# Attention scores computed as two row tiles of 64 contraction rows, in place of one product of 128 rows for each batch element

## The diff under test

The 128 contraction rows are cut into two row tiles of 64 rows, r = 0 and 1. The 8 head pairs fall 4 to each tile, so `qd` needs only 4 column blocks (`QUAR`) and a product is 64 rows by 256 columns. Row tile r writes bank r of the slot: 256 columns of the first batch element of the pair and then 256 of the second. A pair has four fp32 products in place of two, in the order r0 of both batch elements and then r1 of both, and all of them are issued at the place of `S` 0; at the place of `S` 1 TensorE issues nothing. The masks follow the new layout: self-attention adds two products of 64 rows by 512 columns, one in each row tile, and cross-attention four of one row by 256 columns. The builders of `qd` on VectorE and GpSimd write half as many elements. `W` reads the head pairs from their new places.

```diff
-        qd = sbs("qd", [P, HALF, T])
+        qd = sbs("qd", [P, QUAR, T])
...
-                    sp.dma_start(qd[k % 2][r, j, c], qt[k % 2][r, c]).then_inc(qd_in[k % 2].sem, 16)
+                    sp.dma_start(qd[k % 2][r, j % QUAR, c], qt[k % 2][r, c]).then_inc(qd_in[k % 2].sem, 16)
...
-                dve.tensor_tensor(out=qd[k % 2][:, :, c], in0=qt[k % 2][:, c].unsqueeze(1).broadcast_to([P, HALF, P]),
-                                 in1=col_of[:, :].unsqueeze(2).broadcast_to([P, HALF, P]), op=MUL)\
+                dve.tensor_tensor(out=qd[k % 2][:, :, c], in0=qt[k % 2][:, c].unsqueeze(1).broadcast_to([P, QUAR, P]),
+                                 in1=col_of[:, :].unsqueeze(2).broadcast_to([P, QUAR, P]), op=MUL)\
...
-                b = 2 * i + c
-                dst = psS[n % NSLOT][:, 512 * c:512 * c + 512]
-                last = pe.matmul(dst, kst[k % 2][:, b, :, :].rearrange("p g k -> p (g k)"),
-                                 qd[k % 2][:, :, S * b:S * b + S], start=True, stop=a > 1)
+                if c == 1:
+                    return
+                slot, last = psS[n % NSLOT], None
+                for r in range(2):
+                    for e in range(2):
+                        b = 2 * i + e
+                        rows = slice(64 * r, 64 * r + 64)
+                        last = pe.matmul(slot[:, 512 * r + 256 * e:512 * r + 256 * e + 256],
+                                         kst[k % 2][rows, b, :, :].rearrange("p g k -> p (g k)"),
+                                         qd[k % 2][rows, :, S * b:S * b + S], start=e == 0, stop=a > 1 and e == 1,
+                                         skip_group_check=True)
+                        if a > 1 and e == 1:
+                            last.then_inc(scored.sem, 1)
                 if a == 0:
-                    last = pe.matmul(dst, eye_bf[:, :, :].rearrange("p g k -> p (g k)"),
-                                     mask_t[:, :].unsqueeze(1).broadcast_to([S, HALF, S]), start=False, stop=True)
+                    for r in range(2):
+                        rows = slice(64 * r, 64 * r + 64)
+                        pe.matmul(slot[:, 512 * r:512 * r + 512], eye_bf[rows, :, :].rearrange("p g k -> p (g k)"),
+                                  mask_t[rows, :].unsqueeze(1).broadcast_to([S, HALF, S]), start=False, stop=True,
+                                  skip_group_check=True).then_inc(scored.sem, 1)
                 if a == 1:
-                    last = pe.matmul(dst, pm_bias[s][:, b, :, :].rearrange("p g k -> p (g k)"), ones_row[:, :],
-                                     start=False, stop=True)
-                last.then_inc(scored.sem, 1)
+                    for r in range(2):
+                        for e in range(2):
+                            last = pe.matmul(slot[:, 512 * r + 256 * e:512 * r + 256 * e + 256],
+                                             pm_bias[s][:, 2 * i + e, :, :].rearrange("p g k -> p (g k)"),
+                                             ones_row[:, 0:256], start=False, stop=True, skip_group_check=True)
+                        last.then_inc(scored.sem, 1)
...
                 for c in range(2):
                     for t in range(NJJ):
-                        last = pe.matmul(psS[n % NSLOT][:, VB * c + 36 * t:VB * c + 36 * t + 36],
+                        o = VB * (t // 2) + 36 * (2 * c + t % 2)
+                        last = pe.matmul(psS[n % NSLOT][:, o:o + 36],
                                          pr[:, n % 2, c, P * t:P * t + P],
-                                         vb[k % 3][:, 2 * i + c, :, 2 * t:2 * t + 2, :]
+                                         vb[k % 3][:, 2 * i + t // 2, :, 4 * c + 2 * (t % 2):4 * c + 2 * (t % 2) + 2, :]
                                          .rearrange("p g j v -> p g (j v)"), start=True, stop=True)
```

More of the change, by code:

```diff
@@ L22 @@
 HALF = H // 2
+QUAR = HALF // 2
 NJJ = HALF // 2
@@ L43 @@
 POOL_CST = 8 + NS + 3 + 4 + 2 * 3 + 4 + 4 + 2 + 2
-DVE_CST = 23 + NA + 1
+DVE_CST = 26 + NA + 1
 GENERAL = [f"G{i}" for i in range(7 - 2 * NSLOT)]
@@ L283, in build @@
         ones = sb("ones", [P, P])
-        eye_bf = sb("eye_bf", [S, 2, S], BF16)
+        eye_bf = sb("eye_bf", [P, 2, S], BF16)
         ones_row = sb("ones_row", [1, T], BF16)
@@ L299, in build @@
         by_8 = sb("by_8", [P, H])
-        col_of = sb("col_of", [P, HALF])
+        col_of = sb("col_of", [P, QUAR])
         bv_col, bv = sb("bv_col", [P, NA]), sb("bv", [P, NA, D])
@@ L320, in build @@
         q_diag = sb("q_diag", [S, S])
-        mask_t = sb("mask_t", [S, S], BF16)
+        mask_t = sb("mask_t", [P, S], BF16)
         q_any = sb("q_any", [P, T])
@@ L616, in spread_ @@
                 pool.wait_ge(*done(it, scored, 2 * NPAIR * (k - 1)))
-                pool.tensor_tensor(out=qd[k % 2][:, :, c], in0=qt[k % 2][:, c].unsqueeze(1).broadcast_to([P, HALF, P]),
-                                 in1=col_of[:, :].unsqueeze(2).broadcast_to([P, HALF, P]), op=MUL)\
+                pool.tensor_tensor(out=qd[k % 2][:, :, c], in0=qt[k % 2][:, c].unsqueeze(1).broadcast_to([P, QUAR, P]),
+                                 in1=col_of[:, :].unsqueeze(2).broadcast_to([P, QUAR, P]), op=MUL)\
                     .then_inc(qd_second.sem, 1)
@@ L777, in _ @@
             dve.wait_ge(pool_cst.sem, POOL_CST)
-            for gg in range(2):
-                dve.tensor_copy(eye_bf[:, gg, :], ident[0:S, 0:S]).then_inc(dve_cst.sem, 1)
+            for half in (slice(0, S), slice(S, P)):
+                for gg in range(2):
+                    dve.tensor_copy(eye_bf[half, gg, :], ident[half, half]).then_inc(dve_cst.sem, 1)
             dve.tensor_copy(perm_q.rearrange("p (j g d) -> p g j d", g=2, d=DK),
@@ L788, in _ @@
                 .then_inc(dve_cst.sem, 1)
-            dve.tensor_reduce(col_of[:, :], by_8[:, :].rearrange("p (j g) -> p j g", g=2), axis=AX.X, op=ADD)\
+            dve.tensor_reduce(col_of[:, :], by_8[:, :].rearrange("p (r j g) -> p j r g", r=2, g=2), axis=AX.XY, op=ADD)\
                 .then_inc(dve_cst.sem, 1)
@@ L793, in _ @@
             dve.tensor_scalar(m_open[:, :], m_int[:, :], 0.0, None, ALU.not_equal).then_inc(dve_cst.sem, 1)
-            dve.wait_ge(dve_cst.sem, 9)
+            dve.wait_ge(dve_cst.sem, 11)
             dve.tensor_reduce(q_open[:, :], m_open[:, :], axis=AX.X, op=ALU.max).then_inc(dve_cst.sem, 1)
-            dve.wait_ge(dve_cst.sem, 10)
+            dve.wait_ge(dve_cst.sem, 12)
             dve.tensor_scalar(q_diag[:, :], ident[0:S, 0:S], q_open[:, 0:1], None, MUL).then_inc(dve_cst.sem, 1)
@@ L805, in _ @@
             dve.wait_ge(pe_cst.sem, 1)
-            dve.tensor_scalar(mask_t[:, :], psG[0:S, 0:S], 1.0, -MASKED, SUB, MUL).then_inc(dve_cst.sem, 1)
+            for half in (slice(0, S), slice(S, P)):
+                dve.tensor_scalar(mask_t[half, :], psG[0:S, 0:S], 1.0, -MASKED, SUB, MUL).then_inc(dve_cst.sem, 1)
             dve.wait_ge(pe_cst.sem, 3)
@@ L1092, in _ @@
             uses = step_uses
-            pe.wait_ge(dve_cst.sem, 11)
+            pe.wait_ge(dve_cst.sem, 13)
             pe.wait_ge(pool_cst.sem, POOL_CST)
@@ L1100, in _ @@
                 .then_inc(pe_cst.sem, 1)
-            pe.wait_ge(dve_cst.sem, 20)
+            pe.wait_ge(dve_cst.sem, 23)
             pe.matmul(psG[:, :], perm_o, raw[:, 2, :, :].rearrange("p a n -> p (a n)"), start=True, stop=True)\
```

## The computation

```python
H, DK = 16, 8                                    # heads, features of a head
scores = jnp.einsum('bhqd,bhkd->bhqk', q, k) / math.sqrt(D_K)      # per batch element 16 x 64 x 64
scores = jnp.where(mask == 0, NEG, scores)       # self-attention and cross-attention only
attn = jax.nn.softmax(scores, axis=-1)
out = jnp.einsum('bhqk,bhkd->bhqd', attn, v)
```

## Where the time went without the edit

| what | value |
|---|---|
| time, median of 3 (lowest, highest) | 1521.37 us (1520.53, 1522.27) |
| profiled execution, its span | 1515.0 us |
| PE matmul busy | 1303.5 us, 86% |
| VectorE busy | 913.4 us, 60% |
| ScalarE / GpSimd busy | 498.9 us, 33% / 314.6 us, 21% |
| L1174 (score products), PE busy | 330.8 us in 512 records, 733 ns each |
| chain that ended last, by engine | PE 57%, DVE 20%, issue 14% |
| granted clock in six stretches of 30 us from 950 to 1130 us | 0.94, 0.83, 0.89, 0.77, 1.00, 0.89 |

### One profiled run, no edit

One profiled execution on the slowest core, in us unless ns is written; L12 is line 12 of the kernel. 1 busy time (PEld: TensorE's weight loads), 2 busy tenths in 40 slices (PEclk: granted clock), 3 DMA queues, 4 the chain that ended last, 5 costly groups with the idle time before them and its releaser, 6 DMA issues.

```text
span 1515.0 us, 20694 instructions
## 1 busy us (share of the span) xinstructions
PE 1303.5 (86%) x6063; PEld 771.2 (51%) x6063; DVE 913.4 (60%) x2528; ACT 498.9 (33%) x879; POOL 314.6 (21%) x292
## 2 busy tenths in 40 slices
PE   1889988988898897888988998898889999788898
PEld 0444455555554454554654445545555445545566
DVE  1566656775567636876566555676556654577653
ACT  0333233334342233333433223333434213333252
POOL 4123222110123213111022222211112321221100
PEclk9999798899999779898999669888999967989899
DMA  4100001000100001000000000100010000010000
GB/s 131 36 8 4 4 8 32 8 8 1 37 8 4 5 1 35 12 8 1 15 23 8 4 4 8 32 8 8 1 37 8 4 4 1 12 28 15 1 1 14
DMA packets 33896, 22.17 MB, mean 15 GB/s; under 512 B 9200, under 2 KB 29424, under 8 KB 33776
## 3 DMA queue, kind: packets, MB, share of 16 engines
q1 hardware_dynamic: 33776, 20.70, 5.3%
HBM read 11.51 MB, written 2.36 MB: 9 GB/s over the span
## 4 chain that ended last, share of the span: by engine, by line
PE 57%; DVE 20%; issue 14%; POOL 3%; SPq 2%; ACT 2%; DMA 1%; DVEq 0%; POOLq 0%; ACTq 0%
PE psS L1174 13%; PE psS L1205 10%; DVE rmax L924 4%; PE psS L1263 4%; PE psS L1193 4%; PE psS L1269 4%; DVE tr L919 3%; PE psT L1217 3%; PE psG L1149 2%; PE psS L1244 2%; PE psG L1226 2%; DVE on L954 2%; PE psT L1188 2%; PE psS L1180 2%; DVE rd L949 2%
## 5 line engine op out<-in xcount | busy, mean ns | idle before, releaser
L1174 PE MATMUL psS<-qd,kst 128*128 128x512 f32 x512 | 330.8, 733 | 16.4 <-DVE qd L932 6.3
L1205 PEld LDWEIGHTS psS<-vb,pr 128*128 128x128 f32 x2048 | 270.7, 210 | 51.5 <-issue 28.2
L625 POOL TENSOR_TENSOR dd<-heads_eq,m 64x512 bf16<-64x512 bf16 x128 | 132.6, 1036 | 758.6 <-DVE m L942 758.6
L919 DVE STREAM_TRANSPOSE tr<-psS 128x512 f32<-128x512 f32 x256 | 183.2, 716 | 157.4 <-PE psS L1180 71.8
L1205 PE MATMUL psS<-vb,pr 128*128 128x36 f32 x2048 | 272.5, 293 | 4.0 <-ACT pr L711 3.8
L722 ACT ACTIVATE o<-psT 64x128 f32<-64x128 f32 x256 | 68.8, 269 | 500.3 <-PE psT L1217 497.2
L924 DVE TENSOR_REDUCE rmax<-tr 128x32 f32<-128x1024 f32 x128 | 156.1, 1220 | 4.4
L711 ACT ACTIVATE pr<-psS 128x1024 f32<-128x1024 f32 x128 | 131.1, 1025 | 27.0 <-PE psS L1193 25.0
L1069 DVE SCALAR_TENSOR_TENSOR acc<-psS,wsel,acc 128x128 f32<-128x128 f32 x252 | 70.8, 344 | 103.1 <-PE psS L1269 103.0
L1269 PEld LDWEIGHTS psS<-e,eht 128*128 128x128 f32 x1008 | 120.9, 193 | 22.6 <-issue 21.0
L1174 PEld LDWEIGHTS psS<-qd,kst 128*128 128x128 f32 x512 | 90.3, 219 | 65.3 <-issue 50.7
(11 more groups left out here) (171 smaller groups left out, 1421.4 us busy)
## 6 DMA issues: line engine op xcount, KB each, us to landing
qd<-qt SPq DMA_DIRECT2D x160, 32.0 KB, 2.0
xt<-in_x SPq DMA_DIRECT2D x9, 256.0 KB, 3.1
ct<-in_ctx SPq DMA_DIRECT2D x9, 256.0 KB, 3.4
pm_int<-in_mask_Bx1x1xS_if SPq DMA_DIRECT2D x9, 256.0 KB, 3.6
out<-acc SPq DMA_DIRECT2D x9, 256.0 KB, 2.3
qd<-qt SPq DMA_DIRECT2D x96, 16.0 KB, 1.8
e<-in_L_ffn_fw SPq DMA_DIRECT2D x1, 1024.0 KB, 5.8
w<-in_L_xattn_ff_w SPq DMA_DIRECT2D x2, 256.0 KB, 5.0
```

What stands on the lines that cost most here:

```text
L625: pool.tensor_tensor(out=dd[:, n % 2, :].rearrange("p (c q) -> p c q", q=32), in0=heads_eq[:, :].unsqueeze(2).broadcast_to([64, 16, 32]), ...
L919: dve.transpose(tr[:, 512 * c:512 * c + 512], psS[n % NSLOT][:, 512 * c:512 * c + 512])\
L1174: last = pe.matmul(dst, kst[k % 2][:, b, :, :].rearrange("p g k -> p (g k)"), qd[k % 2][:, :, S * b:S * b + S], start=True, stop=a > 1)
L1205: last = pe.matmul(psS[n % NSLOT][:, VB * c + 36 * t:VB * c + 36 * t + 36], pr[:, n % 2, c, P * t:P * t + P], vb[k % 3][:, 2 * i + c, :, 2 ...
```

## Forecast, written ahead of the run

It took TensorE's period T, S0, O, H, S1, W as the bound, with round trips for the normalized output and the exponential. Terms -15, -65, +65, -4 and +5 us sum to -14 us: 1507 us, range 1475 to 1540.

## Timing with the edit

Change in run time: +5.6%.

The changed kernel takes 1611.17 us (median; 1600.41 to 1618.16) against 1521.82 us before, taken again beside it. The ratio is 1.0556 with a 95% interval of 1.0492 to 1.062: it is slower by 5.6%. The prediction was 1507 us, range 1475 to 1540, so the time is far outside, on the side to which it gave 0.32.

What follows compares the result with a forecast made beforehand.

Steps and rivals of the forecast that it cites:

- the side to which it gave 0.32: Whole kernel: the changed kernel is slower than before, chance 0.32, against faster 0.56 and the same 0.12.
- the overlap of neighbouring products: Score products on TensorE: only tile 0's last pass meets tile 1's first, about 30 us, half reaching the path: -15 us.
- the longer `S0` fills the waits of `O` and `T`: TensorE, `S1` moved ahead of `O`: nearly all of 48.1 us and the 22.6 us for the maxima go, -65 us.
- `W` loses its cover: TensorE before `W`: without `S1`, 0.8 to 1.6 us exposed in most pairs at full clock, few at lower: +65 us.
- VectorE has the scores sooner: VectorE's row maxima: scores arrive earlier, so the 22.6 us wait for the maxima goes, within the -65 us.
- the `qd` builds: Building of `qd`: smaller builds save time, -4 us.
- more records and tile switches: Score products on TensorE: four more records and tile switches cost +5 us.
- The counter case: No products overlap, `W`'s wait also exposed in slow stretches and masked pairs, about +0.3 us in half the pairs: 1535 us.

## Review

### Why the prediction was wrong

In this part `S0` and `S1` are the two places at which the kernel before issues the scores of a pair, `O` is the transpose of an earlier pair's output behind `S0`, `H` the subtraction of the maxima, `W` the 16 records of probabilities times values, of 36 columns each, behind `S1`, and `T` the transpose of the row maxima. "Wide" work has full height and many columns.

The prediction said: the overlap of neighbouring products saves little, the longer `S0` fills the waits of `O` and `T`, `W` loses its cover for about as much, and the sum is -14 us. The kernel got 89 us slower.

**The main cause is TensorE's granted clock, which fell from 0.886 to 0.755.** At the lower level (1.2 GHz) the same 16 records of `W` take 3.63 us in place of 1.95 us, and all of `W` together 353.4 us in place of 272.5 us. TensorE's work other than the score products grew from 972.7 to 1153.2 us, +180.5 us; the score products fell by 114.0 us, time without work grew by 17.1 us, and the span of the profiled execution by the sum, 83.6 us. The step of the prediction that failed is one that it did not take: it priced everything at the mix of clocks of the kernel before, gave a change of that mix no term, and did not ask whether the change would cause one. The Trainium skill, TensorE: Matmul & The Clock Gate, Part 1, says that the throttled clock is the default and that activity releases it, and names the two levels, 1.2 and 2.4 GHz; the levels and a clock that depends on what TensorE does agree with the traces here.

**Why the clock fell, as far as the runs tell.** The change does two things to the wide work: it halves it, counted as rows times columns of the score products, and it leaves none between `H` and `W`. Both lower the clock.
- The place alone: with both full-height products ahead of `O`, none between `H` and `W`, and no row tiles, the kernel took 1608 us at a clock of 0.836. TensorE was busy 79.8 us longer with the very same matmuls.
- The amount: keeping the change and adding one product of 128 rows by 512 columns at the start of each pair restores exactly the amount of before. The clock rose from 0.755 to 0.818, `W` fell from 353.4 to 311.7 us, and all other work of TensorE from 1153.2 to 1017.8 us; with the added work itself the kernel took 1656 us.
- The amount and the place: with that same product between `H` and `W` in 88 of 128 pairs the clock was 0.880, `W` took 283.7 us, all other work of TensorE 973.1 us, and the kernel 1512 us. That product gives back more than it costs.
- The height: row tile 0 ahead of `O` and row tile 1 between `H` and `W`, never side by side, gave 1869 us at 0.642, where full height at the same places, with as many columns and for about the same time, had 0.886. Twice as many weight loads for the scores came with it and are not divided from the height.
- The columns: full-height products of half the columns ahead of `O`, with thin one-row products for the rest, gave 1773 us at 0.662, with no row tiles.

Set side by side, the four kernels with the whole amount of score work had clocks of 0.886, 0.880, 0.836 and 0.818, and the four with half of it 0.755, 0.692, 0.662 and 0.642.

Idle time for the exponential is not the cause by itself: with the row tiles apart `W` waited 0.2 us and the clock was the lowest. Whether it has a share in what the place costs is open, as wide work put between `H` and `W` also covers that wait (42.6 us at the start of the pair, 12.1 us there). Nor do two row tiles at work together pull the clock down: they are there in the 1512 us kernel too. What also stays open is how the place and the amount combine. Side by side and spread over both places, as stretches of up to 0.64 us, the row tiles gave 1741 us at 0.692, below the bunched ones at 0.755, which no run here explains.

**The overlap.** The prediction let only the last pass of tile 0 meet the first of tile 1, 0.21 us a pair, as if the products started strictly in turn; a pair would then take 1.51 us. The trace shows 0.97 us for the four products of a pair where two full-height ones took 1.72 us: nearly all of tile 1 runs beside tile 0, 0.75 us saved at the full clock. The order of issue, all of tile 0 and then all of tile 1, does no harm: with the row tiles apart, a product in rows 64 to 127 started at 125.39, together with an earlier one in rows 0 to 63 and 0.40 us ahead of the next earlier one. The Trainium skill, TensorE: Matmul & The Clock Gate, Part 3, The mechanism, has tiles in different row groups run side by side, which this agrees with, and matmuls start in strict program order, from which these starts differ. The term was too small, and right in sign.

**The waits.** `O`'s wait for the normalized output was to vanish from 48.1 us; it fell to 14.2 us, for the most part right. `T`'s wait for the row maxima was to vanish from 22.6 us; it stayed at 22.2 us. The step that failed there is "VectorE has the scores sooner": VectorE runs its own fixed order, and side work stands between its two score transposes (L922), behind which the maxima (L927) come. Its part of the chain in the changed kernel:

```profile
1024.38 0.87 DVE x L876 x3
1025.28 0.72 DVE tr L922
1025.99 0.76 DVE st L847 x4
1026.85 0.39 DVE mv L851 x4
...
1027.36 0.73 DVE tr L922
1028.11 1.23 DVE rmax L927
```

The scores of that pair were there before 1024 (TensorE began them at 1022.18 and was at the next unit at 1023.81), and the second transpose (L922) came at 1027.36, behind statistics of another unit. `W`'s wait for the exponential was to grow by 65 us; it grew from 3.8 to 40.4 us, by 36.6 us. So both terms were about twice too large, -65 us against -34.3 us and +65 us against +36.6 us, and that their sum of zero was close to the measured +2.3 us is luck. No run isolates the small terms for the `qd` builds (-4 us) and for more records and tile switches (+5 us).

**The counter case** (no products overlap and the waits grow, 1535 us) had the sign and not the mechanism: the products overlap, and the loss is in the speed of everything else.

### What to carry to other kernels

Where a trace shows both levels of TensorE's clock, the first question on a change is not what it adds to TensorE but how much wide work (full height, many columns) it takes out, and from between which thin stretches (few columns a product, as in `W`); price it with the clock of a trial, not with the old one. Row tiles do give their speed-up, but halving the wide work can cost more than it saves: here 114 us saved on the scores, 180 us lost elsewhere. A useless full-height product in the thin stretch is a cheap test for this, and here it brought 1611 us down to 1512 us.

### What the hardware showed that was not expected

- Two row tiles of 64 rows, four products of 256 fp32 columns, issued one tile after the other, took 0.97 us at the full clock, against 1.72 us for the same scores at full height: the two row tiles run beside each other. In another arrangement a product in rows 64 to 127 started 0.40 us ahead of an earlier one in rows 0 to 63.
- The granted clock of the same computation, without added work, lay between 0.642 and 0.886 by the arrangement of the score products alone, and the time between 1522 and 1869 us, with TensorE busy 86% of the span at 0.886 and 93% at 0.642. A busy TensorE was no sign of a fast one.
- Useless work made a kernel faster: 128 products more, 99 us less.
